# The last attention of a fused two-layer kernel: negated scores, an earlier split of shared weights, a moved router product and split products

### Which function is being tuned?

```python
# attention (rotated q, k; 4 query heads per key head)
scores = einsum('bnqhd,bnkhd->bnhqk', qb, kw) / sqrt(128)
scores = where(mask, scores, -1e30)
probs  = softmax(scores)
x = x + (einsum('bnhqk,bnkhd->bnqhd', probs, vw).reshape(b, t, H * D) @ out_kernel)
# experts
xf = layernorm(x)
scores = sigmoid(xf @ w_router)           # 32 experts, groups of 4, 6 chosen
comb   = weights of the 6 chosen experts
routed = sum_e comb[:, e] * ((silu(xf @ gate_w[e]) * (xf @ up_w[e])) @ down_w[e])
shared = (silu(xf @ sh_gate_w) * (xf @ sh_up_w)) @ sh_down_w
x = x + routed + shared
```

### Which lines change?

1. Scores are multiplied by the negative scale and the causal mask is subtracted, so that their negatives are stored; the minimum of a row is then the negated maximum, and the exponential is taken with scale -1. One small DVE instruction per unit (the negation) is gone.
2. ACT splits the first two experts' weights one turn of the loop earlier, and the shared weights two turns earlier; POOL does its part of the shared weights before the norm that it used to do first. `guSL` lies 2 KB further on, so that both parts of the shared weights fit into memory that the query weights no longer use.
3. Batch 0's router product (`logits1(0)`) stands behind the output product of the same turn instead of ahead of it.
4. Batch 1's shared product writes to banks 4 and 5 instead of 2 and 3, and reports its gate half and its up half apart. The gate half of the first expert pair follows at once, then the turns of the shared result, then the up half.

```diff
-        guSH, guSL = (at(n, [P, KD, 2 * SHW], AT_CTX + i * 6 * KB, F32R) for i, n in enumerate(("guSH", "guSL")))
+        guSH, guSL = (at(n, [P, KD, 2 * SHW], AT_CTX + i * 8 * KB, F32R) for i, n in enumerate(("guSH", "guSL")))
...
+        SHARED6 = ps[4:6]
...
             gate_up_low(1, 0, gu1[1], 2 * CW)
-            norm(14, 26, 1)
             pool.wait_ge(guH_ready, 3)
             nc.gpsimd.tensor_tensor(guSL[:], gush[:], guSH[:].bitcast(F32), ALU.subtract).then_inc(guL_ready, 1)
+            norm(14, 26, 1)
...
                         last = nc.scalar.activation(P5[:, u % 2, h, :], P5[:, u % 2, h, :], ACT.Exp,
-                                                    bias=nmax5[:, 1, u * GH + h:u * GH + h + 1],
+                                                    bias=nmax5[:, u * GH + h:u * GH + h + 1], scale=-1.0,
                                                     accum_out=sum5[:, 0, u * GH + h:u * GH + h + 1])
...
-                if s == B * NKV:
-                    act.wait_ge(in_sh, 32)
-                    nc.scalar.activation(guSH[:], gush[:], ACT.Copy).then_inc(guH_ready, 1)
...
+                if s == B * NKV - 4:
+                    split_gate_up(1, 0, 0)
                 if s == B * NKV - 3:
-                    split_gate_up(1, 0, 0)
+                    split_gate_up(2, 1, 0)
                 if s == B * NKV - 2:
-                    split_gate_up(2, 1, 0)
+                    act.wait_ge(in_sh, 32)
+                    act.wait_ge(p5_done, PROJ5.index(("q", 6)) + 1)
+                    nc.scalar.activation(guSH[:], gush[:], ACT.Copy).then_inc(guH_ready, 1)
...
                     then(nc.vector.scalar_tensor_tensor(
-                        out=P5[:, u % 2], in0=ps[4][:].rearrange("p (h k) -> p h k", h=GH), scalar=SCALE,
-                        in1=causal.unsqueeze(1).broadcast_to([P, GH, P]), op0=ALU.mult, op1=ALU.add))
-                    then(nc.vector.reduce_max(nmax5[:, 0, u * GH:(u + 1) * GH], P5[:, u % 2], AX.X))
-                    nc.vector.tensor_scalar(nmax5[:, 1, u * GH:(u + 1) * GH], nmax5[:, 0, u * GH:(u + 1) * GH], -1.0, None,
-                                            ALU.mult).then_inc(soft5, 1)
+                        out=P5[:, u % 2], in0=ps[4][:].rearrange("p (h k) -> p h k", h=GH), scalar=-SCALE,
+                        in1=causal.unsqueeze(1).broadcast_to([P, GH, P]), op0=ALU.mult, op1=ALU.subtract))
+                    nc.vector.tensor_reduce(nmax5[:, u * GH:(u + 1) * GH], P5[:, u % 2], AX.X, ALU.min).then_inc(soft5, 1)
...
-            def gate_up6(step, b, par, width):
+            def gate_up6(step, b, par, width, parts=range(2), banks=None):
...
-                for i in range(2):
+                shared_last = banks is not None
+                banks = banks or ps[2 * b:2 * b + 2]
+                for i in parts:
+                    if shared_last and i:
+                        pe.wait_ge(tanh1_done, 2)
                     part = slice(i * width, (i + 1) * width)
-                    last = product3(ps[2 * b + i][:, 0:width],
+                    last = product3(banks[i][:, 0:width],
                                     [(xH[:, k, tokens], xL[:, k, tokens], high[:, k, part], low[:, k, part])
                                      for k in range(KD)], True, True)
-                last.then_inc(gu6_done, 1)
+                    if i == 0 and shared_last:
+                        last.then_inc(gu6_done, 1)
+                if shared_last:
+                    last.then_inc(up6_done, 1)
+                elif 1 in parts:
+                    last.then_inc(gu6_done, 1)
...
-                if s == B * NKV + 1:
-                    pe.wait_ge(xT_ready, 10)
-                    logits1(0)
...
                     if u % NKV == NKV - 1:
                         last.then_inc(proj_done, 1)
+                if s == B * NKV + 1:
+                    pe.wait_ge(xT_ready, 10)
+                    logits1(0)
...
-            gate_up6(0, 1, None, SHW)
+            gate_up6(0, 1, None, SHW, banks=SHARED6)
+            gate_up6(1, 1, 1, CW, parts=[0])
             pe.wait_ge(h6_ready, FIRST6[0, 1])
             turn6(1, shared)
-            gate_up6(1, 1, 1, CW)
+            gate_up6(1, 1, 1, CW, parts=[1])
```

More of the change, by code:

```diff
@@ L244, in late @@
             return t
-        nmax5 = late("nmax5", 2, GH * B * NKV)
+        nmax5 = late("nmax5", GH * B * NKV)
         sum5 = late("sum5", 2, GH * B * NKV)
@@ L369, in perceiver @@
             sem(n) for n in ("w0H_ready", "w0L_ready", "d0H_ready", "d0L_ready", "hT0L_ready", "down0_done"))
+        up6_done = sem("up6_done")
         hTH_ready, hTL_ready = sem("hTH_ready"), sem("hTL_ready")
@@ L873, in silu6 @@
                     act.wait_ge(gu6_done, FIRST6[step, b] if fixed else B * step + b + 1)
-                    nc.scalar.activation(sg6[:, b, 0:width], ps[2 * b][:, 0:width], ACT.Silu).then_inc(silu6_done, 1)
+                    gate = SHARED6[0] if fixed and (step, b) == (0, 1) else ps[2 * b]
+                    nc.scalar.activation(sg6[:, b, 0:width], gate[:, 0:width], ACT.Silu).then_inc(silu6_done, 1)
             def turned6(step, n, batches=range(B)):
@@ L1528, in products6 @@
                     if e is None:
-                        last = nc.vector.tensor_tensor(h6[:, b, IT * M1 - SHW:IT * M1], ps[2 * b + 1][:, 0:SHW],
+                        if b:
+                            dve.wait_ge(up6_done, 1)
+                        last = nc.vector.tensor_tensor(h6[:, b, IT * M1 - SHW:IT * M1], (SHARED6 if b else ps)[1][:, 0:SHW],
                                                        sg6[:, b, :], ALU.mult)
@@ L2084, in gate_up6 @@
                 elif step:
-                    pe.wait_ge(h6_ready, FIRST6[0, b])
+                    if not b:
+                        pe.wait_ge(h6_ready, FIRST6[0, b])
                 else:
```

### What did one profiled run look like?

One profiled execution on the slowest core, in us unless ns is written; L12 is line 12 of the kernel. 1 busy time (PEld: TensorE's weight loads), 2 busy tenths in 40 slices (PEclk: granted clock), 3 DMA queues, 4 the chain that ended last, 5 costly groups with the idle time before them and its releaser, 6 DMA issues.

```text
span 654.6 us, 9331 instructions
## 1 busy us (share of the span) xinstructions
PE 620.4 (95%) x3112; PEld 468.0 (71%) x3112; DVE 473.3 (72%) x892; ACT 327.0 (50%) x753; POOL 382.9 (58%) x270
## 2 busy tenths in 40 slices
PE   9998999999999999999999998999869988999997
PEld 6665558667676675866766587777436668999997
DVE  6698997889998898888989736756776865342433
ACT  3655916729165390753804423563225743555652
POOL 2867798798767687676875303370000422877772
PEclk9999998999999999999999999999979979999999
DMA  8800000001000041003300070400650101545400
GB/s 307 302 1 1 1 1 1 1 0 33 2 1 1 2 184 73 1 1 130 144 2 1 1 301 6 193 1 1 242 222 2 45 0 62 181 153 196 139 22 16
DMA packets 12521, 48.62 MB, mean 74 GB/s; under 512 B 1856, under 2 KB 2240, under 8 KB 11200
## 3 DMA queue, kind: packets, MB, share of 16 engines
q1 hardware_dynamic: 12192, 47.58, 19.5%
q10 hardware_dynamic: 288, 0.53, 0.3%
HBM read 47.84 MB, written 0.26 MB: 73 GB/s over the span
## 4 chain that ended last, share of the span: by engine, by line
PE 71%; DVE 12%; POOL 7%; ACT 5%; issue 4%; DVEq 0%; POOLq 0%; ACTq 0%
PE ps L1728 10%; PE ps L2005 7%; PE ps L2007 7%; PE ps L2006 7%; POOL psums L508 5%; PE ps L1716 3%; PE ps L1717 3%; PE ps L1715 3%; PE ps L1998 3%; ACT S L692 2%; PE ps L2178 2%; PE ps L1632 2%; PE ps L1698 2%; PE ps L1673 2%; PE ps L1672 2%
## 5 line engine op out<-in xcount | busy, mean ns | idle before, releaser
L508 POOL TENSOR_TENSOR psums<-psums,S 128x512 f32<-128x512 f32 x108 | 142.3, 1317 | 14.6 <-POOL psums L508 0.4
L1728 PE MATMUL ps<-S,V 128*128 128x512 f32 x256 | 129.0, 592 | 0.3 <-ACT S L692 0.3
L1054 DVE SCALAR_TENSOR_TENSOR S<-ps,krstd,maskT 128x512 f32<-128x512 f32 x128 | 95.3, 746 | 24.8 <-PE ps L1717 23.1
L1715 PE MATMUL ps<-QH,KH 128*128 128x512 f32 x128 | 92.2, 720 | 1.0 <-DVE S L1054 1.0
L1080 DVE TENSOR_TENSOR S<-S,ps 128x512 f32<-128x512 f32 x128 | 79.1, 676 | 8.9 <-PE ps L1741 8.9
L580 POOL TENSOR_TENSOR guL<-gu,guH 128x1408 fp32r<-128x1408 f32 x16 | 51.4, 3212 | 57.0 <-ACT guH L859 57.0
L692 ACT ACTIVATE S<-S 128x512 f32<-128x512 f32 x128 | 73.1, 636 | 7.0 <-DVE S L1080 7.0
L1044 DVE TENSOR_TENSOR ps<-ps,S 128x512 f32<-128x512 f32 x104 | 71.4, 686 | 0.0
L1534 DVE SCALAR_TENSOR_TENSOR h<-ps,comb,sg 128x176 f32<-128x176 f32 x64 | 22.7, 396 | 60.5 <-ACT sg L874 60.5
L492 POOL TENSOR_TENSOR KL<-K,KH 128x512 fp32r<-128x512 f32 x32 | 42.1, 1315 | 29.3 <-ACT K L629 21.8
L1728 PEld LDWEIGHTS ps<-S,V 128*128 128x128 f32 x256 | 46.4, 189 | 14.6 <-issue 5.0
(11 more groups left out here) (276 smaller groups left out, 1635.8 us busy)
## 6 DMA issues: line engine op xcount, KB each, us to landing
gu<-in_gu SPq DMA_DIRECT2D x16, 704.0 KB, 5.1
dn<-in_down SPq DMA_DIRECT2D x12, 384.0 KB, 3.0
ctxF<-in_ctxT SPq DMA_DIRECT2D x8, 512.0 KB, 11.0
wo<-in_wo SPq DMA_DIRECT2D x2, 2048.0 KB, 9.8
w<-in_w SPq DMA_DIRECT2D x1, 2560.0 KB, 8.4
d<-in_d SPq DMA_DIRECT2D x1, 2304.0 KB, 15.0
wq<-in_wq SPq DMA_DIRECT2D x4, 512.0 KB, 12.3
wsw<-in_wsw SPq DMA_DIRECT2D x1, 2048.0 KB, 7.4
```

The costliest lines, as they stand in the source:

```text
L508: nc.gpsimd.tensor_tensor(psums[n % 2][:], S[:, 0, :] if j == 1 else psums[n % 2][:], S[:, j, :], ALU.add).then_inc(psum_step, 1)
L1054: nc.vector.scalar_tensor_tensor(out=S[:, j, :].rearrange("p (h q) -> p h q", h=GH), in0=SC[j % 3][:].rearrange("p (h q) -> p h q", h=GH), ...
L1715: mm(SC[j % 3][:], KH[:, keys], QH[:], start=True, stop=False)
L1728: last = mm(PO[:], V[n // 2 % 2][:, j, n % 2, :], S[:, j, :], start=(j == 0), stop=(j == NT - 1))
```

### How long did it take before?

| what | value |
|---|---|
| median of 3 runs | 655.3 us (654.98 to 656.1) |
| the profiled execution's own time | 656.41 us |
| its span | 654.6 us |
| PE busy | 620.4 us (95%) |
| DVE busy | 473.3 us (72%) |
| ACT busy | 327.0 us (50%) |
| POOL busy | 382.9 us (58%) |
| chain that ended last | PE 71%, DVE 12%, POOL 7%, ACT 5%, issue 4% |

### What was predicted before the run?

PE was taken to set the end. 5.9 us around batch 0's router wait, 1.0 us near the end, and a few tenths from the negation, offset about equally by earlier splits, gave net 7 us: 648.3 us, range 646.0 to 651.0.

### Faster or slower?

Faster: a run takes 0.76% less time than it did.

The changed kernel takes 650.4 us (median of 4 runs, 650.04 to 651.33) beside 655.7 us of the kernel before on the same chip (4 runs, 654.98 to 656.83): a ratio of 0.9924, 95% interval 0.9911 to 0.9936. In a second session it took 650.1 (6 runs) beside 654.3 (11 runs): 0.9934, 0.992 to 0.9948. The forecast was 648.3 us with the range 646.0 to 651.0: 650.4 lies inside it, 0.6 us from its upper end.

A forecast was written before the change was run, and what follows sets the result against it.

The forecast's parts named there:

- The cause: Ahead of batch 0's router product: DVE's negation takes 2.29 us, ending with POOL's subtraction; the router's copy waits, PE idles 2.45 us.
- reached the end whole: Around 463 to 550 us PE is busy almost without a break, so its gains or losses there should reach the end whole.
- Taken away three times over: PE's 2.45 us idle: negation gone, POOL's subtraction some 9 us earlier, output product ahead of router product; idle about 0.2.
- The way to a slower kernel: Earlier splits make PE wait, its clock falling for a whole middle turn; another wait opens behind router's place: about 657 us; slower 0.03.
- The filled wait near the end: PE's idle 1.24 us ahead of the turns of batch 1 is filled by half a product: 1.0 us.
- the half-speed term: Behind PE's idle: output product 3.76 to 1.89 us, product with V 1.91 to about 1.0, router product 1.06 to about 0.5.

### Why was the prediction right, and why its sum was too large?

**The cause was named rightly.** The kernel got faster, by 5.3 us in the first session (650.4 beside 655.7) and 4.2 in the second, because one DVE instruction no longer makes TensorE wait. In the kernel before, DVE negated four columns of row maxima; that instruction usually takes 0.17 us and took 2.29, ending within 0.02 us of the end of a subtraction of 128x1536 elements on POOL. The copy that the router product needs stood behind it, so PE idled for 2.45 us and then worked at half speed. Replacing the maximum and its negation by the minimum of negated scores, alone, took the kernel from 655.3 to 650.2 us, with POOL's subtraction still at the same place. So that one removed instruction explains nearly all of the measured gain. What was gained reached the end whole, as forecast: from 560 us to the end the traces of the two kernels stay 5.1 us apart.

**"Taken away three times over" was right, and it means that the parts don't add up.** The earlier splits alone gave 3.4 us (651.85), the router product behind the output product alone 2.7 us (652.57), the negated scores alone 5.1 us: 11.2 us together, while the whole change, with batch 1's products in halves besides, gives 5.3. Each takes away the same wait in its own way: DVE has nothing to wait for, POOL is not in the way, or PE has other work meanwhile. With the splits and the router product put back, the changed kernel took 648.7 us, against 650.1 us for the whole change in the same session; beside the removed negation those two parts give nothing that these runs show. The way to a slower kernel that the forecast named, a fall of the clock in the middle turns because of the earlier splits, did not come: from 488 to 640 us the granted clock is 1.00 in both profiles of the changed kernel.

**The filled wait near the end was right.** The 1.24 us ahead of the turns of batch 1's shared result are gone, and the trace shows 0.9 us from it where 1.0 was forecast. From the turns of batch 0's shared result to the end the kernel before takes 116.8 us, with the negated scores alone 116.9, with the negated scores and the halves 116.0.

**The step that did not hold is the half-speed term, carried over from one trace to the medians.** The prediction counted about 3.4 us for the work behind the wait that ran at half speed: the output product 3.76 us instead of 1.89, the product with V 1.91 instead of 1.0, and smaller ones. On the traces it came out: the stretch with the wait shrank by 5.8 us where 5.9 was forecast, and nine small products put into the wait, which leave it as long but keep PE busy, shrank the stretch by 3.3 us. But over the runs these products gave only 1.4 us (653.84 beside 655.26). The same shortfall stands in the other runs: in the traces the stretch is 5.5 us shorter with the earlier splits alone and 4.3 with the router product alone (the whole spans 5.3 and 3.7), and their medians gain 3.4 and 2.7.

The forecast subtracted what it read in one execution from the median of the runs, as if half-speed time elsewhere stayed as it was. It does not. The execution that was read took 656.41 us at a granted clock of 0.987, the slowest kind; of 19 others two were like it, and the rest had 0.989 to 0.992. It has the half-speed stretch at 100 to 104 us, which costs 1.0 us and which five of the eight traces lack, the one with the nine products among them. Without it this execution would take about 655.4 us (an estimate), which is the median.

**The other side of the same error:** the changed kernel has half-speed stretches of its own that come and go. Its first profile had one at 460 to 464 us (granted clock 0.57), ahead of the work that the change touches, which cost 1.7 us; the second profile of the same kernel had none there (1.00), and its span was 647.0 instead of 649.5 us. The executions of the changed kernel lie at 648.8 us with a granted clock of 0.995 and at 650.0 to 651.3 with 0.992. The forecast of 648.3 fits the first kind; the median is of the second.

Runs at the same granted clock have about the same amount of half-speed time, so they show what the rest of the change gave. At 0.992 the kernel before takes 654.05 us (median of 11 runs of both sessions) and the changed kernel 650.4 (8 runs): 3.7 us, and the two waits that the change removes are 2.45 and 1.24 us long. The agreement is rough: the negated scores alone, which remove the first wait only, still give 3.4 us at 0.992 (650.7, 2 runs). The nine products, which remove no wait, take 653.85 at 0.992 (7 runs), only 0.2 below the kernel before. So of the gain in medians, 5.3 and 4.2 us in the two sessions, an estimated 1.6 and 0.5 us is left for half-speed time, where 3.4 was forecast.

The Trainium skill, page "TensorE: Matmul & The Clock Gate", section "What's actually happening", says of the slow matmuls at a kernel's start that their number is run-variable, since it depends on the phase of the clock's monitor when the kernel starts. The two profiles of the changed kernel agree that it varies, later in a kernel too: 0.57 and 1.00 in the same four microseconds. No run here shows whether the phase is the reason.

**What stays open.** Only one execution of the kernel before left a trace, so it isn't seen in which of its runs the stretch behind the wait, at 526 to 533 us, is at half speed. That some lack all or part of it would fit their granted clocks and the small gain of the filled wait; that the median executions of the changed kernels have other half-speed stretches, as at 100 or 460 us, would fit them too. The runs don't tell the two apart. What the earlier splits cost by themselves isn't settled either: in the changed kernel POOL holds DVE's rotation of the queries for 1.95 us instead of 0.69 at 516.7 us, but at equal clocks the kernel with and without the earlier splits and the moved router product differ by 0.1 to 0.4 us only.

### What carries over to other kernels?

A tiny instruction that takes far longer in one place than its twins can be worth more than a large one: look at what ran on the neighbouring engine when it ended, and whether it can be folded into the one before it. When several parts of a change remove the same wait, count it once. And before a slow-clock stretch of one trace goes into a sum, compare that execution's time and granted clock with the other runs: here it was one of the slowest, 1.1 us above the median from which its sum was subtracted. Comparing runs of both kernels at the same granted clock helps to tell the removed waits from half-speed time.

### What was not expected of the hardware?

Which DVE instructions wait for POOL was finer than expected. Beside a running POOL subtraction with two inputs in SBUF, a scalar multiply of 128x4 took 2.29 us instead of 0.17, the rotation's addition of two SBUF tiles 1.95 instead of 0.69, and a minimum of two 128x8 tiles in the router 1.80 where the maximum of the same tiles just ahead of it took 0.17; a row reduction (0.69), a copy (0.41) and a cast (0.41) from PSUM and a subtraction with one input in PSUM (0.42) ran beside it at full speed. The Trainium skill, page "SBUF — State Buffer", section "Who interferes with whom", says that scalar multiplies, copies and casts can contend with POOL, that instructions with two SBUF inputs do where POOL reads SBUF, and that a reduction never does on this chip. The numbers above agree; the copy and the cast, which read PSUM here, were not held.

The spread of the granted clock was the other surprise: the same kernel took 648.8 or 651.2 us in one session, a difference of 2.4 us, about half of the whole gain of the change.
